# Expert weights read back in eight transfers of two chunks, and a new order of steps

## The edit

SyncE reads the weights of a batch back in four pairs of transfers, each pair for two chunks and each with a semaphore of its own, and GpSimd waits before every second chunk. The lists of steps of all engines are in another order, with other PSUM banks. No step is added or dropped; the `keep_warm` matmuls are 26 in both lists.

```diff
+WC = 2
-        wb_ready = sem("wb_ready")
+        wb_ready = sems("wb_ready", NC0 // WC)
                 rows_c = wgt_rows[b].rearrange("(c e q) p -> e c (q p)", e=2, q=QT)
-                for e in range(2):
-                    sp.dma_start(wb[b % 2][I0 * e:I0 * (e + 1)],
-                                 rows_c[e][None].broadcast_to([I0, NC0, S])).then_inc(wb_ready, 16)
+                for i in range(NC0 // WC):
+                    c = slice(WC * i, WC * (i + 1))
+                    for e in range(2):
+                        sp.dma_start(wb[b % 2][I0 * e:I0 * (e + 1), c],
+                                     rows_c[e, c][None].broadcast_to([I0, WC, S])).then_inc(wb_ready[i], 16)
             def weigh0(b, c):
-                if c == 0:
-                    pool.wait_ge(wb_ready, 32 * (b + 1))
+                if c % WC == 0:
+                    pool.wait_ge(wb_ready[c // WC], 32 * (b + 1))
```

The order of TensorE's list, cut to the parts where batch 3 of the first attention and batch 2 of the second one stand (lines shortened to these steps):

```diff
 # first attention: batch 3 leaves the group and goes behind up0 25 and down0 of batch 0
-(keep_warm, 9, 7) ... (keep_warm, 4, 3), (scores, 0, 0, 3) ... (keep_warm, 5, 5), (scores, 0, 3, 4)
-(scores_T, 0, 3, 4), (less_max, 0, 3, 4) ... (values, 0, 3, 4) ... (turn_att, 0, 3, 6) ... (project_out, 0, 3, 6)
+(keep_warm, 9, 7) ... (keep_warm, 3, 4), (scores, 0, 0, 3) ... (keep_warm, 2, 0) ... (scores, 0, 3, 0)
+(down0, 0, 8, 3), (down0, 1, 0, 7), (turn_weights, 2, 6), (turn_max, 0, 3, 5), (up0, 24, 4), (up0, 25, 6),
+(scores_T, 0, 3, 0), (less_max, 0, 3, 0) ... (values, 0, 3, 5) ... (turn_att, 0, 3, 6) ... (project_out, 0, 3, 7)
 # first mixture: where batch 0's down0 begins, and what lies between the weights of batch 3 and its down0
-(up0, 14, 7), (project_out, 0, 3, 6), (gate, 2, 4), (turn_weights, 1, 5), (down0, 0, 0, 3)
-(turn_weights, 3, 7), (down0, 1, 5, 6) ... (up0, 21, 7) ... (up0, 35, 6) ... (down0, 2, 8, 5), (down0, 3, 0, 7)
+(up0, 23, 4), (turn_weights, 1, 6), (down0, 0, 0, 3)
+(turn_weights, 3, 5), (up0, 31, 4) ... (up0, 34, 7), (down0, 2, 4, 6) ... (down0, 2, 8, 6), (router, 0, 7),
+(down0, 3, 0, 6), (up0, 35, 5), (down0, 3, 1, 6)
 # second attention: batch 2 goes in among down0 of batch 3
-(down0, 3, 8, 7), (turn_x, 2, 2, 6), (keep_warm, 1, 5), (project_q, 1, 2, 7), (keep_warm, 2, 6), (scores, 1, 2, 0)
+(down0, 3, 1, 6), (turn_scores, 0, 7), (keep_warm, 2, 4), (turn_x, 2, 2, 5), (down0, 3, 2, 6),
+(project_q, 1, 2, 5), (down0, 3, 3, 6), (down0, 3, 4, 6), (scores, 1, 2, 0), (down0, 3, 5, 6)
```

More of the change, by code:

```diff
@@ L437, in _ @@
[L437 to L445, removed]
+                (clear,), (fill, 0), (root, 0, 0), (fill, 1), (tau_heads,), (fill_ones,), (root, 0, 2), (root, 0, 1),
@@ new lines, in _ @@
+                (root, 0, 3), (residual_base, 0, 2), (residual_base, 0, 0), (k_block, 1), (residual_base, 0, 3),
+                (residual_base, 0, 1), (root, 1, 0), (residual_base, 1, 0), (root, 1, 1), (residual_base, 1, 1),
+                (root, 1, 2), (residual_base, 1, 2), (weigh0, 0, 0), (weigh0, 0, 1), (weigh0, 0, 2), (weigh0, 0, 3),
+                (weigh0, 0, 4), (weigh0, 0, 5), (weigh0, 0, 6), (weigh0, 0, 7), (residual_base, 2, 0), (root, 2, 0),
+                (weigh0, 1, 0), (weigh0, 1, 1), (weigh0, 1, 2), (weigh0, 1, 3), (weigh0, 1, 4), (weigh0, 1, 5),
@@ new lines, in _ @@
+                (weigh0, 1, 6), (weigh0, 1, 7), (weigh0, 2, 0), (weigh0, 2, 1), (weigh0, 2, 2), (weigh0, 2, 3),
+                (weigh0, 2, 4), (weigh0, 2, 5), (weigh0, 2, 6), (weigh0, 2, 7), (residual_base, 2, 1), (root, 2, 1),
+                (root, 1, 3), (residual_base, 1, 3), (root, 3, 0), (part_less, 0, 0), (part_less, 0, 1),
+                (root, 3, 1), (weigh0, 3, 0), (part_less, 1, 0), (root, 2, 2), (weigh0, 3, 1), (weigh0, 3, 2),
+                (weigh0, 3, 3), (residual_base, 2, 2), (weigh0, 3, 4), (weigh0, 3, 5), (weigh0, 3, 6),
@@ L446, in _ @@
+                (weigh0, 3, 7), (part_less, 1, 1), (residual_base, 2, 3), (root, 2, 3), (gate_onehot, 0, 0),
+                (gate_onehot, 0, 1), (root, 3, 2), (root, 3, 3), (part_less, 3, 0), (part_less, 2, 0),
+                (part_less, 3, 1), (part_less, 2, 1), (gate_onehot, 1, 0), (gate_onehot, 1, 1),
             ):
@@ L603, in _ @@
[L603 to L632, removed]
+                (ctx_twice,), (delta_copy, 7), (normalise, 0, 0), (head_delta,), (xnT_copy, 0, 0, 5), (rows_copy, 4),
@@ new lines, in _ @@
+                (k_copy, 1, 3), (q_copy, 0, 0, 5), (normalise, 0, 2), (normalise, 0, 1), (xnT_copy, 0, 1, 7),
+                (xnT_copy, 0, 2, 1), (normalise, 0, 3), (q_copy, 0, 1, 7), (q_copy, 0, 2, 1), (nmT_copy, 0, 0, 3),
+                (exp, 0, 0, 0, 0), (exp, 0, 0, 1, 1), (exp, 0, 0, 2, 2), (exp, 0, 0, 3, 3), (nmT_copy, 0, 1, 0),
+                (xnT_copy, 0, 3, 1), (att_u_copy, 0, 0, 3), (nmT_copy, 0, 2, 7), (q_copy, 0, 3, 6),
+                (attT_copy, 0, 0, 7), (exp, 0, 1, 0, 0), (exp, 0, 1, 1, 1), (exp, 0, 1, 2, 2), (exp, 0, 1, 3, 3),
@@ new lines, in _ @@
+                (exp, 0, 2, 0, 4), (exp, 0, 2, 1, 5), (exp, 0, 2, 2, 6), (exp, 0, 2, 3, 7), (normalise, 1, 0),
+                (att_u_copy, 0, 1, 5), (att_u_copy, 0, 2, 7), (xnT_copy, 1, 0, 5), (attT_copy, 0, 1, 6),
+                (tanh0, 0, 5), (attT_copy, 0, 2, 6), (tanh0, 1, 4), (tanh0, 2, 6), (normalise, 1, 1), (tanh0, 3, 5),
+                (xnT_copy, 1, 1, 4), (gate_tanh, 0, 7), (tanh0, 4, 3), (normalise, 1, 2), (tanh0, 5, 6),
+                (gate_tanh, 1, 4), (xnT_copy, 1, 2, 7), (tanh0, 6, 2), (tanh0, 7, 5), (tanh0, 8, 7), (tanh0, 9, 6),
@@ new lines, in _ @@
+                (tanh0, 10, 3), (tanh0, 11, 5), (wgtT_copy, 0, 7), (tanh0, 12, 6), (tanh0, 13, 7), (tanh0, 14, 3),
+                (tanh0, 15, 4), (tanh0, 16, 6), (tanh0, 17, 7), (tanh0, 18, 5), (tanh0, 19, 3), (tanh0, 20, 6),
+                (tanh0, 21, 7), (tanh0, 22, 5), (gate_tanh, 2, 2), (tanh0, 23, 4), (wgtT_copy, 1, 6),
+                (nmT_copy, 0, 3, 5), (wgtT_copy, 2, 6), (tanh0, 24, 4), (normalise, 2, 0), (tanh0, 25, 6),
+                (exp, 0, 3, 0, 0), (xnT_copy, 2, 0, 5), (exp, 0, 3, 1, 1), (exp, 0, 3, 2, 2), (exp, 0, 3, 3, 3),
@@ new lines, in _ @@
+                (q_copy, 1, 0, 6), (att_u_copy, 0, 3, 5), (tanh0, 26, 5), (nmT_copy, 1, 0, 4), (attT_copy, 0, 3, 6),
+                (exp, 1, 0, 0, 0), (exp, 1, 0, 1, 1), (normalise, 2, 1), (exp, 1, 0, 2, 2), (xnT_copy, 2, 1, 7),
+                (exp, 1, 0, 3, 3), (q_copy, 1, 1, 7), (normalise, 1, 3), (att_u_copy, 1, 0, 5), (xnT_copy, 1, 3, 7),
+                (tanh0, 27, 7), (nmT_copy, 1, 1, 3), (tanh0, 28, 4), (attT_copy, 1, 0, 5), (exp, 1, 1, 0, 0),
+                (exp, 1, 1, 1, 1), (exp, 1, 1, 2, 2), (exp, 1, 1, 3, 3), (gate_tanh, 3, 5), (tanh0, 29, 4),
@@ new lines, in _ @@
+                (att_u_copy, 1, 1, 7), (normalise, 3, 0), (tanh0, 30, 3), (wgtT_copy, 3, 5), (part_cast, 0, 0),
+                (tanh0, 31, 4), (attT_copy, 1, 1, 7), (part_cast, 0, 1), (tanh0, 32, 5), (xnT_copy, 3, 0, 4),
+                (tanh0, 33, 3), (tanh0, 34, 7), (normalise, 3, 1), (part_cast, 1, 0), (xnT_copy, 3, 1, 7),
+                (part_cast, 1, 1), (router_exp, 0), (tanh0, 35, 5), (normalise, 2, 2), (xnT_copy, 2, 2, 5),
+                (q_copy, 1, 2, 5), (nmT_copy, 1, 2, 7), (normalise, 2, 3), (exp, 1, 2, 0, 0), (xnT_copy, 2, 3, 7),
@@ new lines, in _ @@
+                (exp, 1, 2, 1, 1), (q_copy, 1, 3, 7), (exp, 1, 2, 2, 2), (exp, 1, 2, 3, 3), (att_u_copy, 1, 2, 3),
+                (nmT_copy, 1, 3, 7), (exp, 1, 3, 0, 4), (exp, 1, 3, 1, 5), (exp, 1, 3, 2, 6), (exp, 1, 3, 3, 7),
+                (xsel_copy, 0, 0, 0, 4), (attT_copy, 1, 2, 3), (xsel_copy, 0, 0, 1, 5), (att_u_copy, 1, 3, 7),
+                (gelu, 0, 0, 6, 5), (attT_copy, 1, 3, 4), (gatedT_copy, 0, 0, 7), (gelu, 0, 1, 2, 1),
+                (normalise, 3, 2), (gelu, 0, 2, 7, 4), (xnT_copy, 3, 2, 5), (normalise, 3, 3), (part_cast, 3, 0),
@@ L633, in _ @@
+                (xnT_copy, 3, 3, 6), (xsel_copy, 0, 1, 0, 3), (part_cast, 2, 0), (part_cast, 3, 1),
+                (gelu, 0, 3, 5, 4), (router_exp, 1), (gatedT_copy, 0, 1, 5), (xsel_copy, 0, 1, 1, 6),
+                (gatedT_copy, 0, 2, 3), (part_cast, 2, 1), (gelu, 0, 4, 6, 4), (gelu, 0, 5, 3, 2),
+                (gelu, 0, 6, 1, 0), (gatedT_copy, 0, 3, 7), (gatedT_copy, 0, 4, 5), (gelu, 0, 7, 3, 2),
                 (y_copy_last, 0, 7), (xsel_copy, 1, 0, 0, 7), (xsel_copy, 1, 0, 1, 6), (xsel_copy, 1, 1, 0, 7),
-                (xsel_copy, 1, 1, 1, 6), (gelu, 1, 0, 7, 5), (gelu, 1, 1, 6, 4), (gelu, 1, 2, 3, 2),
@@ L635, in _ @@
-                (gelu, 1, 3, 7, 5), (gelu, 1, 4, 4, 1), (gelu, 1, 5, 6, 2), (gelu, 1, 6, 7, 5),
-                (gatedT_copy, 1, 0, 1), (gatedT_copy, 1, 1, 6), (gelu, 1, 7, 4, 3), (gatedT_copy, 1, 2, 6),
-                (gatedT_copy, 1, 3, 5), (gatedT_copy, 1, 4, 7), (y_copy_last, 1, 6),
+                (gelu, 1, 0, 6, 5), (gelu, 1, 1, 7, 4), (gelu, 1, 2, 3, 2), (gelu, 1, 3, 6, 5),
+                (gatedT_copy, 1, 0, 7), (gatedT_copy, 1, 1, 3), (xsel_copy, 1, 1, 1, 7), (gatedT_copy, 1, 2, 6),
@@ L638, in _ @@
```

(99 more changed lines are left out.)

79 lines of the change are left out of this document (29 added, 50 removed).

## The program it belongs to

```python
x = x + xcond0(layernorm(x), ctx, ctx, tau, delta)      # 16 heads of 8
# ffn0, on h = layernorm(x)
router_logits = sigmoid(h @ gate_w + gate_b)            # 16 experts
expert_values, expert_indices = top_k(router_logits, k=2)
expert_values = expert_values / sum(expert_values)
all_outputs = einsum('bsei,eid->bsed', silu(hg) * hu, experts_wd)   # hidden 64 each
x = x + h + mlp_shared(h) + sum(expert_values * selected(all_outputs))
x = x + xcond1(layernorm(x), ctx, ctx, tau, delta)
x = x + ffn1(layernorm(x))                              # 8 experts, each takes its 65 best tokens
```

## Baseline

| | before |
|---|---|
| time, median of 3 runs | 189.82 us (189.6 to 189.9) |
| the profiled execution's own time | 190.01 us |
| its span in the profile | 188.1 us |
| TensorE matmul busy | 174.8 us, 93% |
| VectorE busy | 116.5 us, 62% |
| ScalarE busy | 100.3 us, 53% |
| GpSimd busy | 72.1 us, 38% |
| granted TensorE clock | 1.00 in the whole span |

### One profiled run, no edit

How to read it: one execution, slowest core, us unless ns; L and a number is a source line. 1 busy time by engine, 2 the same in 40 slices (tenths; PEclk the granted TensorE clock), 3 DMA queues, 4 the chain that set the end, 5 groups by cost and what they waited for, 6 DMA issues and landing times.

```text
span 188.1 us, 4270 instructions
## 1 busy us (share of the span) xinstructions
PE 174.8 (93%) x1538; PEld 140.4 (75%) x1538; DVE 116.5 (62%) x354; ACT 100.3 (53%) x262; POOL 72.1 (38%) x142
## 2 busy tenths in 40 slices
...
GB/s 151 363 445 422 160 0 5 5 0 58 170 3 24 204 99 135 117 106 3 0 0 5 0 0 0 3 0 3 2 0 0 3 0 3 56 2 3 0 0 56
...
## 3 DMA queue, kind: packets, MB, share of 16 engines
...
## 4 chain that ended last, share of the span: by engine, by line
PE 60%; DVE 14%; issue 8%; ACT 6%; POOL 5%; DMA 4%; SPq 0%; ACTq 0%; POOLq 0%; DVEq 0%
PE ps L1186 8%; PE ps L1175 7%; PE ps L1098 6%; PE ps L1208 5%; DVE nm L718 4%; PE ps L1113 4%; DMA gated_wide<-wgt_rows 4%; ACT probs L511 4%; POOL hid L429 3%; PE ps L989 3%; PE ps L1153 3%; PE ps L925 3%; PE ps L1024 3%; PE ps L1163 2%; PE ps L1013 2%
## 5 line engine op out<-in xcount | busy, mean ns | idle before, releaser
L511 ACT ACTIVATE probs<-ps 128x512 f32<-128x512 f32 x32 | 16.9, 606 | 10.2 <-PE ps L1024 10.1
L1098 PE MATMUL ps<-xnT,wg_sb 128*128 128x256 f32 x72 | 22.0, 393 | 0.3 <-ACT xnT L489 0.2
L718 DVE TENSOR_REDUCE nm<-ps 128x16 f32<-128x1024 f32 x16 | 18.9, 1220 | 4.4 <-PE ps L992 3.7
L479 ACT ACTIVATE xn<-xs,shift,rstd 128x128 f32<-128x128 f32 x32 | 14.0, 489 | 13.9 <-POOL shift L393 13.9
L592 ACT ACTIVATE wg_sb<-ps,cols_sb 128x130 f32<-128x130 f32 x64 | 17.8, 387 | 5.7 <-PE ps L1186 5.1
L779 DVE SCALAR_TENSOR_TENSOR sg<-sg,ps 128x256 f32<-128x256 f32 x32 | 13.3, 415 | 11.3 <-ACT sg L546 11.2
L546 ACT ACTIVATE sg<-ps 128x256 f32<-128x256 f32 (+1 forms) x36 | 13.1, 378 | 12.6 <-PE ps L1098 12.4
L1098 PE MATMUL ps<-xnT,wu_sb 128*128 128x256 f32 x64 | 19.0, 379 | 0.0
L1113 PE MATMUL ps<-wd_sb,hid 128*128 128x128 f32 x144 | 18.3, 278 | 0.7 <-POOL hid L429 0.7
L413 POOL TENSOR_TENSOR hid<-hid,score 128x1040 f32<-128x1040 bf16 x4 | 8.4, 2114 | 26.7 <-DVE hid L848 26.7
L1113 PEld LDWEIGHTS ps<-wd_sb,hid 128*128 128x128 f32 x144 | 17.1, 192 | 1.5 <-POOL hid L429 1.2
...
## 6 DMA issues: line engine op xcount, KB each, us to landing
...
```

The source lines that it names most:

```text
L479: act.activation(xn[b][:, q, :], xs[b][:, q, :], ACT.Identity, bias=shift[b][:, q:q + 1], scale=rstd[b][:, q:q + 1]).then_inc(xn_ready[b], 1)
L511: act.activation(probs[n % 2][:, 2 * r:2 * r + 2, :], ps[:, bank, :].rearrange("p (j s) -> p j s", j=2), ACT.Exp, scale=ISQ).then_inc(prob ...
L718: dve.tensor_reduce(nm[n % 2][:, qt, :, 0:HG], src, AX.X, ALU.max, negate=True).then_inc(max_ready, 1)
L1098: ins = pe.matmul(ps[:, bank, k * S:(k + 1) * S], w[:, e, :].rearrange("d e i -> d (e i)"), xnT[b][:], start=True, stop=True)
```

## On the chip

Run time went up by 0.88%.

The kernel takes 192.05 us at the median of 6 runs (191.23 to 196.69) against 189.86 us in 6 runs of the kernel before; two further runs of the changed kernel took 190.21 and 194.99 us. The ratio is 1.0088, with a 95% interval of 1.005 to 1.0126. In a second series, on another chip, the same two kernels gave 190.99 us (10 runs) and 190.06 us (19 runs), a ratio of 1.0004 (0.9956 to 1.0053). The first series has the changed kernel 0.5 to 1.3% slower, the second cannot tell the two apart, and the forecast of 1.4 us less (0.7%) lies outside both intervals.

The account below looks back on a forecast made before the run. TensorE was taken as the bound, busy 174.8 of 188.1 us. Gains of 1.5, 0.6 and about 0.4 us make 2.5 us; less 1.1 us for new stalls, net 1.4 us less: 188.4 us, range 186.3 to 190.8.

Parts of the forecast that it names:

- The transfers alone win little: Paired reads of batch 1's weights: first two chunks some 4 us sooner, winning about 0.4 of TensorE's 0.68 us wait.
- The order as a gain of 2.1 us, less 1.1 us for new stalls: Reordered attention steps win 1.5 and 0.6 us; attention and mixture steps queueing on ScalarE and VectorE cost 1.1 us.
- The second attention of batch 2 among batch 3's down products: Batch 2's attention among batch 3's down0 lets its maxima run while TensorE multiplies; gain 1.5 us.
- The attention of batch 3 to fill the 1.40 us wait: Batch 3's first attention inside the first mixture fills waits like TensorE's 1.40 us one at 79 us; gain 0.6 us.
- Six more issues a batch cost TensorE nothing: On SyncE, six more transfer issues for each batch were to cost TensorE no time.
- Pairs keep ahead of GpSimd: GpSimd needs 0.56 us or more a chunk, so weights read in pairs were to arrive before it needs them.
- The way to a slower kernel through batch 3's late weights: Weights needed about 8 us after transpose take near 12; if TensorE waits, 191.8 us; slower in any way had 0.28.
- GpSimd's 0.56 us for a product: GpSimd's time for a chunk of weights, taken as 0.56 us or more.
- The filler: TensorE's keep_warm matmuls, 4.02 us for nine, 0.45 each; their count was taken as unchanged.
- The clock was read as full in the whole span: TensorE's granted clock was taken as 1.00 throughout.

## Looking back

### Why the prediction was wrong

The forecast was 188.4 us with a gain of 1.4 us; 192.05 us was measured, and 190.99 us in a second series. The main cause of the measured outcome is the new order: alone, with the two whole transfers kept, it makes the kernel 3.6% slower (197.19 us), while the eight transfers alone make it 1.2% faster (187.8 us). Together the order takes back what the transfers win: the changed kernel's executions without disturbance (three of ten in the second series, 189.2 to 189.9 us) are level with the kernel before, and a fall of the clock or a late full clock at the start, where they occur, come on top. One place in the order weighs most. GpSimd's two steps for batch 1 of the second attention stand behind all eight products of batch 2 instead of behind two, and TensorE's wait for them ends between 83 and 88 us, after 1.8 to 2.2 us. Moved up by four products, they alone bring the changed kernel to 188.5 us, 1.1% below the kernel before.

- "The transfers alone win little", about 0.4 us: this step failed first, by a factor of about five. The first chunks did land 4 us sooner, as forecast. The share was read from the one wait of TensorE that names a product, 0.68 us. The other wait, 1.40 us ahead of the turn of batch 1, names ScalarE, and I took it as a hole for the order to fill. It was the same cause two engines back: the turn waited for ScalarE, ScalarE for GpSimd's root, and GpSimd's list stood for 2.37 us on the weights of batch 2. With the transfers alone both waits vanish and the span falls by 2.4 us, the median by 2.3 us.
- The order as a gain of 2.1 us, less 1.1 us for new stalls: this failed in its sign. Neither of the two gains came as forecast (the next two points), and the stalls were mis-sized. From the first scores to the first gather of the second mixture, the new order on top of the transfers costs 2.2 us (117.0 us against 114.8), 3.4 to 4.2 us where the clock falls to half on the way (118.2 and 119.0), and behind that gather 0.5 us more. Against it, the first scores come 0.3 to 0.8 us sooner. With the two GpSimd steps moved up, 1.0 us and the 0.5 us remain, less 0.7 us at the start. By the traces that is not waiting: TensorE is busy 0.8 us longer over the same 1538 matmuls (175.1 against 174.3 us). The reason is open.
- The second attention of batch 2 among batch 3's down products, 1.5 us: mis-sized. TensorE's idle time around it fell from 3.6 to 2.4 us, but four of the filler matmuls had moved there, which cover 0.8 us of the difference. About 0.4 us was won, and the losses before it outweighed that.
- The attention of batch 3 to fill the 1.40 us wait, 0.6 us: missed. Its steps did move there, but the wait came back at 2.23 us, since GpSimd's order set it and not a lack of work on TensorE.
- Six more issues a batch cost TensorE nothing: so it was in the old order, as far as its trace shows; in the new one it stays open. Eight issues hold SyncE for 5.1 to 5.6 us instead of 1.25 us. Batch 2's store left 2.7 us after its data were ready, and GpSimd stood idle for 2.92 us ahead of just those products behind which its two steps for batch 1 wait. A store that leaves before batch 1's reads was not tried.
- Pairs keep ahead of GpSimd: nearly. In one trace of the changed kernel it waited 0.88 us for the second pair of batch 2.
- The way to a slower kernel through batch 3's late weights: it did not happen. In the changed kernel GpSimd waited 0.69 us for them and TensorE not at all; only with the whole transfers did TensorE wait 0.62 us there.
- GpSimd's 0.56 us for a product was read off a merged piece of the chain. Eight take 5.5 us, 0.69 each; nothing hung on it.
- The filler was counted as even (26 matmuls in both). In number that was right, but not in place, as the point on the second attention shows. Six more in the gap left the median where it was.
- The clock was read as full in the whole span. The profile's row says so, but TensorE ran at half of it until 5.5 us in the kernel before, and until 5 to 17 us in the changed one. The forecast had no term for how that moment varies.

The half clock has a smaller part than I first gave it. It follows the gap in about half of the executions and is gone when the gap is closed or filled, but filling the gap did not lower the median (191.19 against 190.99 us, with intervals of half a per cent either way). Between the first scores and the first gather the wait itself costs 1.2 us (117.0 us with it, 115.8 us without), and the half clock, where it comes, 1.2 to 2.0 us more.
